# A two-layer graph network on one core: TensorE's lookup table kept in the layout of the node arrays and split while rows are made, with more steps looked up on TensorE

## The diff under test

Node n = 98 p + k now sits in the table at partition p, in the layout in which the kernel makes c and x1. The ten blocks hold 10 nodes each but the last, which holds 8, so that a step multiplies nine blocks of 480 columns and one of 384. ScalarE rounds a part of the rows and VectorE subtracts, straight from the rows in SBUF: block by block while layer 0's products come, node group by node group in layer 1. The read-back from DRAM is gone. The sources' keys are p * 16 + k // 10, computed for picked steps only. The load of x is cut into three parts and comes first, 32 instead of 42 steps are gathered from x itself, and the order of VectorE's preparation changes. Layer 0's first chunk is counted between the groups of the second. TensorE also looks up 14 steps of layer 1's first chunk and 8 steps of the 37-step chunk in both layers (172 and 179 groups, 168 each before).

```diff
-    FROM_X = 42
+    FROM_X = 32
-    NODE_GROUPS = [32, 32, 18, 10, K - 92]
+    NODE_GROUPS = [30, 30, 20, 10, K - 90]
-    SPAN = R * J
-    TP = N // SPAN
+    J = -(-K // R)
+    R_OF = [min(R, K - j * R) for j in range(J)]
+    J_ORDER = [j for j in range(J) if j != J - 2] + [J - 2]
+    KEY = 16
+    TAIL_PICKED = [PICKED, 8]
...
+        def picked_groups(layer, pair, slot):
+            j = tail_number(pair, slot)
+            if j is not None:
+                return TAIL_GROUPS[j] if j < 2 else 0
+            return 0 if (layer, slot) == (0, 0) and isinstance(pair, int) and pair == 0 else GROUPS
...
-            def load_table(layer):
-                sp.wait_ge((c_stored, x1_stored)[layer], 16 * (len(C_PARTS) - 1, len(NODE_GROUPS))[layer])
-                sp.dma_start(table_in, tables[layer]).then_inc(table_loaded, 16)
...
-            for pair, slot, t0, n in tail_chunks[:2]:
+            for pair, slot, t0, n in tail_chunks[:3]:
                 sp.wait_ge(scanned, at(0, pair, slot) - 1)
                 load_idx(0, pair, slot, t0, n)
...
+            def table_first(layer, part):                 # ScalarE
+                j0, j1 = TABLE_PARTS[layer][part]
+                for r, (a, b) in table_blocks(j0, j1):
+                    ins = act.activation(
+                        table_view(table[:, 0, :], a, b, r), rows_view((rows_sb, x1_sb)[layer], a, b, r), ACT.Copy)
+                ins.then_inc(part_made, 1)
...
                 for pair, slot, _, n in tail_chunks:      # GpSimd
-                    gather(layer, pair, slot, POOLED if tail_number(pair, slot) == 0 else n)
+                    gather(layer, pair, slot, n - (TAIL_PICKED + [0, 0])[tail_number(pair, slot)])
...
                 for g in range(GROUP):                    # TensorE
-                    for j in range(J):
+                    for j in J_ORDER:
+                        made = acc[ring][:, g, :].rearrange("p (d r) -> p d r", d=D)[:, :, 0:R_OF[j]]
                         for part in range(SPLITS):
-                            mm = pe.matmul(acc[side][:, g, :], node_wide[0:TP, side, j, g, :],
-                                           table[0:TP, part, j * W_ROW:(j + 1) * W_ROW],
+                            mm = pe.matmul(made if R_OF[j] < R else acc[ring][:, g, :], node_wide[:, ring, j, g, :],
+                                           table[:, part, j * W_ROW:j * W_ROW + R_OF[j] * D],
...
+            def table_rest(layer, part):                  # VectorE
+                dve.wait_ge(part_made, layer * len(TABLE_PARTS[0]) + part + 1)
+                j0, j1 = TABLE_PARTS[layer][part]
+                for r, (a, b) in table_blocks(j0, j1):
+                    ins = dve.tensor_tensor(
+                        table_view(table[:, 1, :], a, b, r), rows_view((rows_sb, x1_sb)[layer], a, b, r),
+                        table_view(table[:, 0, :].bitcast(fp32), a, b, r), ALU.subtract)
+                ins.then_inc(rest_made, 1)
...
-            hot_chunk(0, 0, 0, first=True)
-            take_parts(0)
-            max_chunk(0, 0, 0, T, first=True, middle=lambda: begin(0, 0, 1, T))
+            first_hot(0)
+            count_steps(0, (0, 1), 0)
+            begin(0, 0, 1)
+            for i in range(GROUPS):
+                if i:
+                    pick_step(0, 0, 1, i)
+                count_steps(0, FIRST_BATCHES_OF[i], 0)
+                if i == 1:
+                    max_chunk(0, 0, 0, T, first=True)
...
             node_stage(0)
-            take_parts(1)
+            first_hot(1)
...
+            begin(1, 0, 0)
+            for i in range(1, GROUPS):
+                pick_step(1, 0, 0, i)
             sum_ahead(0, 0, 0)
```

More of the change, by code:

```diff
@@ L126, in gnn_resnorm @@
         dst_sb = scan[:, 0, 0:STEPS].bitcast(i32)
[L127 to L130, removed]
+        key_src = scan[0:2 * KEY_ROWS, 1, 0:KEY_HALF]
+        key_k = scan[0:2 * KEY_ROWS, 1, KEY_HALF:2 * KEY_HALF]
+        key_p = scan[0:2 * KEY_ROWS, 0, STEPS + 3:STEPS + 3 + KEY_HALF]
+        key = scan[0:2 * KEY_ROWS, 0, STEPS + 3 + KEY_HALF:STEPS + 3 + KEY_HALF + KEY_HALF // 2].bitcast(i16)
+        src_nat = gath[:, 1, 0:STEPS].bitcast(i32)
+        src_main = src_nat[:, 0:(MAIN + 1) * T].rearrange("p (c t) -> p c t", t=T)[:, :, POOLED:T]
+        src_tail = src_nat[:, KEY_AT[1]:KEY_AT[1] + PICKED].unsqueeze(1)
         keep = sb("keep", [P, STEPS], bf16)
@@ L191, in gnn_resnorm @@
         w_loaded = sem("w_loaded")
-        x_loaded = sem("x_loaded")
+        x_loaded = [sem(f"x_loaded{i}") for i in range(3)]
         dst_loaded = sem("dst_loaded")
@@ L273, in rows_done, with side, picked_from @@
         def rows_done(layer, pair, slot):
[L276 to L280, removed]
+            rows_of = [POOLED, TAIL[1] - TAIL_PICKED[1]] + TAIL[2:]
+            all_tail = sum(rows_of[slot::2])
+            first = [T if (of, slot) == (0, 0) else POOLED for of in range(2)]
+            main = (PAIRS - 1) * POOLED
+            start = sum(first[of] + main + all_tail for of in range(layer)) + first[layer] - (0 if slot else FROM_X)
             j = tail_number(pair, slot)
             if j is not None:
-                return 16 * (before + main + sum(rows_of(i) for i in range(slot, j + 1, 2)))
-            return pair * (16 * POOLED) + 16 * (before + first)
+                return 16 * (start + main + sum(rows_of[slot:j + 1:2]))
+            return pair * (16 * POOLED) + 16 * start
+        def picked_groups(layer, pair, slot):
[3 more added lines that the diff above has]
+            return 0 if (layer, slot) == (0, 0) and isinstance(pair, int) and pair == 0 else GROUPS
         def group_number(layer, pair, slot):
-            return pair * (2 * GROUPS) + (layer * LAYER_GROUPS + (slot - FIRST_PE) * GROUPS)
+            return pair * (2 * GROUPS) + (layer * LAYER_GROUPS + (slot - 1 + layer) * GROUPS)
+        def side(layer, slot, i):
+            return (layer * LAYER_GROUPS + (slot - 1 + layer) * GROUPS + i) % 2
         def pe_round(layer, pair, slot):
-            return pair + (layer * PAIRS + slot)
+            return pair + (layer * (PAIRS + 1) + slot)
         def pe_chunk(layer, pair, slot):
[L296 to L302, removed]
+            return pair * 2 + (layer * LAYER_PICKED + slot - 1 + layer)
+        def picked_from(pair, slot):
+            return TAIL[1] - TAIL_PICKED[1] if tail_number(pair, slot) == 1 else POOLED
         PIECES = T * D // BANK
@@ L373, in _ @@
                 sp.dma_start(c_tiles[:, k0:k1, :], rows_sb[:, k0:k1, :]).then_inc(c_stored, 16)
[L376 to L380, removed]
+            sp.wait_ge(key_made, 9)
+            for h in range(2):
+                sp.dma_start(key_dram[:, h * KEY_HALF:(h + 1) * KEY_HALF], key[h * KEY_ROWS:(h + 1) * KEY_ROWS, :])\
+                  .then_inc(key_stored, 16)
+            sp.wait_ge(key_stored, 32)
+            load_srcs(1, 1)
             with sp.Fori(1, PAIRS) as pair:
@@ L460, in _ @@
             act.wait_ge(x_pad, 1)
[L461 to L465, removed]
+            for part, (k0, k1) in enumerate(zip(X_PARTS, X_PARTS[1:])):
+                act.dma_start(x_sb[96:112, k0:k1, :], x_full[96:112, k0:k1]).then_inc(x_loaded[part], 16)
+                act.dma_start(x_sb[112:P - 1, k0:k1, :], x_full[112:P - 1, k0:k1]).then_inc(x_loaded[part], 16)
+                if k0 < NLAST:
+                    m = min(NLAST, k1)
+                    first = (P - 1) * K
+                    act.dma_start(x_sb[P - 1:P, k0:m, :], x[first + k0:first + m, :].rearrange("(p k) d -> p k d", p=1))\
+                       .then_inc(x_loaded[part], 16)
+            def table_first(layer, part):
[4 more added lines that the diff above has]
+                ins.then_inc(part_made, 1)
+            for g, (steps, tiles) in enumerate(PRODS):
                 act.wait_ge(x_turned, g + 1)
@@ L470, in _ @@
                 act.activation(xt[:, g % 2, 0:w], ps_t[g % 2][0:2 * D, 0:w], ACT.Copy).then_inc(xt_ready, 1)
[L472 to L483, removed]
+                if steps:
+                    continue
+                if g > 1:
+                    act.wait_ge(ca_kept, 2 * (g - 1))
+                    for part in range(TABLE_AFTER[g - 2], TABLE_AFTER[g - 1]):
+                        table_first(0, part)
+                if g == len(NODE_PRODS) - 1:
+                    act.wait_ge(ca_kept, 2 * (g + 1))
+                    for part in range(TABLE_AFTER[g - 1], J):
+                        table_first(0, part)
             def widen(number, side, first=False):
@@ L491, in widen, with widen_chunk @@
                    .then_inc(widened, 1)
-            def widen_chunk(layer, pair, slot, more=True):
-                for i in range(2, GROUPS + 2 if more else GROUPS):
-                    widen(group_number(layer, pair, slot) + i, (slot + 1 + i) % 2)
+            def widen_chunk(layer, pair, slot):
+                n = picked_groups(layer, pair, slot)
```

(80 more changed lines are left out.)

276 lines of the change are left out of this document (174 added, 102 removed).

## The computation

```python
# N = 12500 nodes, D = 48 features, 212500 edges sorted by dst (self loops included)
def layer0(h, theta_w, theta_b, phi_w, phi_b, src, dst):
    phi_all = h @ phi_w.T + phi_b
    e = (h[dst] - h[src]) @ theta_w.T + theta_b + phi_all[src]
    return segment_max(e, dst)                       # 0 where a node has no edge
def layer1(h, edge, src, dst, eps):
    m = relu(h[src] + edge)
    return (1.0 + eps[0]) * h + segment_sum(m, dst)
x = layernorm(x + layer0(x, ...))
x = layernorm(x + layer1(x, edge_attr_48, src, dst, eps))
```

## Where the time went without the edit

| what | value |
|---|---|
| time, median of 3 runs | 3723.86 us (3723.52 to 3725.63) |
| profiled execution, its own time | 3727.4 us |
| its span | 3725.7 us |
| mean granted TensorE clock | 0.922 |
| TensorE busy (matmul) | 3089.4 us, 83% |
| GpSimd busy | 2744.2 us, 74% |
| VectorE busy | 2650.1 us, 71% |
| ScalarE busy | 1008.0 us, 27% |
| layer 0's gathers of c (1283) | 1226.4 us busy, 455.5 us idle ahead of them |
| layer 1's gathers of x1 and the 42 of x go by two other names; the page's group of 1325 | 1261.8 us busy, 420.8 us idle ahead of them |
| table multiplications (13440 matmuls) | 2967.5 us busy |

### One profiled run, no edit

One profiled execution on the slowest core, in us unless ns is written; L12 is line 12 of the kernel. 1 busy time (PEld: TensorE's weight loads), 2 busy tenths in 40 slices (PEclk: granted clock), 3 DMA queues, 4 the chain that ended last, 5 costly groups with the idle time before them and its releaser, 6 DMA issues.

```text
span 3725.7 us, 43628 instructions
## 1 busy us (share of the span) xinstructions
PE 3089.4 (83%) x15322; PEld 2654.8 (71%) x15322; DVE 2650.1 (71%) x4816; ACT 1008.0 (27%) x570; POOL 2744.2 (74%) x2867
## 2 busy tenths in 40 slices
PE   4799999999999999991006999999999999999600
PEld 3688888888888888880005888888888888888500
DVE  4888888888888888884234767676776767576724
ACT  2222222222222222220022333333333333333300
POOL 7777777777777777774777777777777777777667
PEclk8899999999999999995558999999999999999855
DMA  5122121212112121211132232323232323222221
GB/s 134 41 47 61 42 64 42 64 42 64 42 42 63 42 64 42 64 37 48 35 89 60 70 87 59 98 59 98 59 98 59 98 59 89 67 70 70 69 50 42
DMA packets 122854, 235.03 MB, mean 63 GB/s; under 512 B 57392, under 2 KB 104209, under 8 KB 112783
## 3 DMA queue, kind: packets, MB, share of 16 engines
q0 software_dynamic: 91200, 70.22, 12.5%
q1 hardware_dynamic: 31496, 163.26, 12.2%
q10 hardware_dynamic: 64, 0.59, 0.1%
HBM read 144.45 MB, written 89.43 MB: 63 GB/s over the span
## 4 chain that ended last, share of the span: by engine, by line
PE 17%; DVE 16%; issue 9%; POOL 8%; ACT 3%; DMA 1%; DVEq 0%; POOLq 0%; ACTq 0%
PE ps_c L691 17%; DVE scan L872 8%; POOL rows_sb L617 5%; DVE rows_sb L901 3%; DVE rows_sb L917 3%; POOL gath L550 3%; ACT node_wide L490 2%; DVE gath L960 1%; DVE ps_t L896 1%; ACT ps_hist L511 1%; ACT ps_t L511 0%; DVE mask L908 0%; DMA gath<-x_rows,idx 0%; DVE spread L1082 0%; DVE gath L924 0%
## 5 line engine op out<-in xcount | busy, mean ns | idle before, releaser
L691 PE MATMUL ps_c<-table,node_wide 125*128 125x480 f32 x13440 | 2967.5, 381 | 305.1 <-issue 200.7
L691 PEld LDWEIGHTS ps_c<-table,node_wide 125*128 125x128 f32 x13440 | 2512.2, 188 | 714.9 <-issue 217.3
L550 POOL DMA_INDIRECT gath<-x_rows,idx x1325 | 1261.8, 952 | 420.8 <-issue 402.1
L550 POOL DMA_INDIRECT gath<-c_rows,idx x1283 | 1226.4, 956 | 455.5 <-issue 384.8
L490 ACT ACTIVATE node_wide<-rows_sb 128x2560 fp32r<-128x2560 bf16 x336 | 787.9, 2346 | 2105.5 <-DVE rows_sb L901 2105.5
L917 DVE TENSOR_TENSOR rows_sb<-ps_c,mask 128x960 f32<-128x960 f32 x336 | 387.4, 1153 | 599.1 <-PE ps_c L691 590.2
L872 DVE TENSOR_TENSOR_SCAN scan<-ps_t,scan,gath 128x64 f32<-128x64 f32 (+1 forms) x2496 | 610.2, 327 | 5.9 <-ACT gath L515 4.6
L901 DVE TENSOR_TENSOR rows_sb<-ps_t,threshold 128x2560 bf16<-128x2560 int16 x336 | 501.0, 1491 | 11.7
L924 DVE TENSOR_REDUCE gath<-rows_sb 128x96 f32<-128x960 f32 x336 | 387.5, 1153 | 11.6
L617 POOL DMA_INDIRECT rows_sb<-scan_rows,end_sb x196 | 206.8, 1055 | 63.5 <-issue 62.0
L827 DVE TENSOR_TENSOR hot_both<-ps_t,dst_lo 128x1024 bf16<-128x1024 f32 x208 | 251.9, 1211 | 0.0
(11 more groups left out here) (111 smaller groups left out, 516.8 us busy)
## 6 DMA issues: line engine op xcount, KB each, us to landing
scan_rows<-scan SPq DMA_DIRECT2D x50, 1536.0 KB, 7.9
spread<-edge_attr SPq DMA_DIRECT2D x24, 1536.0 KB
srcs<-src_tenth SPq DMA_DIRECT2D x48, 448.0 KB, 4.4
gath<-x_rows,idx POOLq DMA_INDIRECT x1325
gath<-c_rows,idx POOLq DMA_INDIRECT x1283
rows_sb<-scan_rows,end_sb POOLq DMA_INDIRECT x196, 2.4
rows_sb<-c_rows SPq DMA_DIRECT2D x1, 2343.8 KB
rows_sb<-x_rows SPq DMA_DIRECT2D x1, 2343.8 KB
```

The source lines that it names most:

```text
L550: pool.indirect_dma_start(gath[:, slot, t * D:(t + 1) * D], None, table, bass.IndirectOffsetOnAxis(ap=idx[:, slot, t:t + 1], axis=0),).the ...
L691: mm = pe.matmul(acc[side][:, g, :], node_wide[0:TP, side, j, g, :], table[0:TP, part, j * W_ROW:(j + 1) * W_ROW], start=(j, part) == (0, ...
```

## A guess before measuring

Both layers were taken as bound by feeding source rows: TensorE, with VectorE, about 64 us a chunk, GpSimd's 50 gathers nearly as long. Savings of 60 + 17 + 14 - 17, given as about 72 us, made 3652 us, range 3625 to 3690.

## Timing with the edit

The edit saved 1.5% of the run time.

| | time, median (lowest to highest) | ratio to the kernel before, 95% interval |
|---|---|---|
| before, beside it on the same chip | 3724.74 us (3723.52 to 3727.39) | 1 |
| after | 3670.23 us (3667.87 to 3674.49) | 0.9854 [0.9837, 0.9871] |

A forecast was written before the change was run, and what follows sets the result against it.

The forecast's parts named there:

- 60 + 17 + 14 - 17: Layer 0 ends 60 us earlier, layer 1's first chunk saves 17, its shorter blocks 14, its tail gives back 17.
- 27 us for layer 0 and 14 for layer 1: Lookup matmuls: a 384-column block saves about 40 ns, 0.16 us a group in layer 0, 0.5 us a chunk in layer 1.
- its time for blocks that save nothing: Whole kernel: 3668 us if blocks of 384 columns save nothing.
- the way to slower: Strided 384-column output halves its matmuls' rate: about 100 ns more on four of each group's forty, near 3800 us; slower 0.05.
- The first lookup: Layer 0's start: without the read-back, TensorE's first lookup comes near 68 us, 58 earlier than 125.8.
- The layer ends about 60 us earlier: Layer 0's end: TensorE and GpSimd both finish near 1645 to 1670 us, and only 8 rows wait.
- The short chunk: 37-step chunk: four groups more on TensorE in layer 0, about 35 us; layer 1's tail about 17 us longer.
- gave back 17 us in layer 1: Layer 1's tail: chunk 37 now waits for four groups and its scan, about 17 us.
- fewer waiting rows: Layer 0's end: only 8 rows wait, where 24 were fetched after the 64-step chunk's scan before.
- Layer 1's first chunk: 50 gathers and 14 looked-up steps side by side end about 16 to 20 us sooner, relative to layer 1's start.
- The node stages stay: Node stages: no change in their time, so no term in the sum.

## Looking back

### Why the prediction was right on the whole, and where it was wrong

The time was forecast as 3652 us, between 3625 and 3690, and was 3670.2: faster, as forecast, by 54.5 us where 72 were expected. The terms of its sum, 60 + 17 + 14 - 17, make 74 and not 72. In the two profiled executions they are 45.9, 17.3, 12.5 and 12.0, and 6.4 us were lost between the layers, for which the sum had nothing.

**The main cause that the runs show is the shorter last block of the table.** With 98 nodes on a partition instead of 100, a step multiplies 384 instead of 480 columns in its last block. Padded back to 480, with all else as in the change, the kernel took 3707.4 us, 37.1 us more, at the same granted clock of 0.94. The prediction had 27 us for layer 0 and 14 for layer 1 from this, and these two terms hold, if a little large: 21.8 us in layer 0 and 11.9 in 23 chunks of layer 1, and the matmul of 384 columns averaged 337 ns against 380. But its time for blocks that save nothing, 3668 us, allowed only 16 us for both; that the measured 3670.2 lies near it is chance, as the blocks did save. The forecast of the way to slower, that an output with gaps would run at half rate, did not come about.

**The first lookup: right in direction, wrong in cause, and too large.** The prediction put layer 0's first lookup at 68 us and gave the missing read-back the credit. It came at 78.5 instead of 125.8 us. The missed 10 us are VectorE's, in two pieces of work that the sum left out. It subtracts the ten blocks of the table, most of them between the node rows: with the subtractions put off, its preparation began 4.4 us earlier (49.9 instead of 54.3 us). And the products of the 32 rows of x are kept only after the preparation, from 65.7 to 72.6 us, 4.5 us of it spent waiting for TensorE.

And the read-back was not what had held the first lookup up. With a read-back of the rows in their new layout and the whole split after it, the first lookup came at 83.3 us, since VectorE was still preparing while the data came back. In the kernel before, too, ScalarE had rounded the first of the table's two parts by 85.2 us, and VectorE came to it only at 108.4 us (ScalarE's timeline, then VectorE's):

```profile
76.58 8.57 ACT L480 ACTIVATE table<-rows_sb 125x2400 fp32r<-125x2400 f32 x2
```

```profile
108.39 8.81 DVE L946 TENSOR_TENSOR rows_sb<-rows_sb,table 125x2400 f32<-125x2400 f32 x2
121.51 0.29 DVE L896 TENSOR_SCALAR ps_t<-srcs 128x128 int32<-128x128 int32 x1 [4.30 <-ACT table L480]
```

What had held it up was for the most part VectorE's order of work: with 42 rows of x instead of 32, kept before VectorE prepares dst, the first lookup came 18.1 us later, at 96.6 us, and the kernel took 3689.2 us, 19.0 more; with the first chunk counted ahead of it, it came 14.7 us later. The old split, from 108.4 to 121.5 us, would be most of the rest.

**"The layer ends about 60 us earlier": it was 45.9.** The step took it that layer 0 follows the first lookup. But 16 us of counting for the first chunk were only moved from ahead of the first lookup to between the groups behind it, and there TensorE waited for VectorE, 10.9 us in four waits up to 140 us, beside VectorE's scan of that chunk. With the counting put back ahead, the kernel took 3666.8 us, no longer than with the change.

**The short chunk: a loss in both layers.** The prediction added four groups of TensorE to layer 0, set against them that only 8 rows are left to wait for, and gave back 17 us in layer 1. With no lookups in the 37-step chunk the kernel took 3644.8 us, 25.4 less than with the change. In layer 0 the lookups put the last lookup 37.1 us later and took 18.4 us off what follows it; in layer 1 the stretch to the last gather grew by 12.0 us against the kernel before. The larger part of layer 0's shorter ending that the prediction put down to fewer waiting rows came at a higher price in lookups; 10.6 us of it were there without these lookups, as the trace of that kernel shows, and would come from the new order of scans, counts and index loads.

**Layer 1's first chunk: the size was right.** 16 to 20 us were forecast, 17.3 measured (120.2 to 102.9 us from the first gather to the second chunk's main block). It is TensorE's nine groups, 79.0 us without a gap, that set the pace there now, and not the 50 gathers. Two parts of the change are needed for it: with the 64 rows all gathered this stretch took 111.5 us, and with the table read back and split after the node stage 124.2 us, more than before. Each was undone with the other in place, so the two do not add up.

**"The node stages stay": the stage between the layers grew by 6.4 us.** In it VectorE now subtracts between the groups, and GpSimd's row fetches beside it take longer; with the subtraction and ScalarE's part put off until the last row was normalised, the stage took 150.2 instead of 155.1 us. The other 1.5 us are not explained. GpSimd's and VectorE's timelines of the kernel after show the longest case:

```profile
1830.38 3.42 POOL L680 DMA_INDIRECT rows_sb<-scan_rows,end_sb  x1 [0.30 <-issue]
```

```profile
1830.25 2.72 DVE L854 TENSOR_TENSOR table<-x_sb,table 128x1440 fp32r<-128x1440 f32 x1
```

The fetch, 0.94 us at the median, took 3.42 us beside a subtraction of 2.72 us. The Trainium skill says on its page "SBUF — State Buffer" (section "SBUF: two separate sides") that GpSimd and VectorE share a pair of SBUF ports under an exclusive lock, and that a VectorE operation with two SBUF inputs holds up a GpSimd operation that reads SBUF. By that, the trace agrees: the subtraction has two SBUF inputs and began first, the fetch reads its row numbers from SBUF, and it waits about as long as the subtraction lasts.

**What stays open.** In layer 0, the parts undone one at a time give 23.9 us together (21.8 for the block, 18.2 for the rows of x and VectorE's order, 5.6 for the late split, 0.2 for layer 1's first chunk, less 18.8 and 3.1), and 45.9 were gained. 10.6 us of the rest are the shorter ending, read from the trace. The remaining 11 us or so would be the split in its old layout on 125 partitions and the new order of the loads, which were not tried by themselves: before the change the split alone stood on the path for 13 us (108.4 to 121.5 us).

### What to carry to other kernels

A layout that spares a few columns of a matmul on the pacing engine is worth its count of repetitions: 43 ns on each of 1404 matmuls, 60 us in all, were 37 us of the time here. When an engine's first start is moved ahead, ask of each piece of work in front whether it is gone or only moved behind: idle time removed came back in full (18.1 us of start, 18.2 us of end), work moved came back as nothing. And near a layer's end, work that is moved from one engine to another to shorten a wait must be priced against what it adds ahead of that wait (37.1 us for 18.4).

### What the runs showed of the hardware that was not expected

A GpSimd gather is held up by a VectorE operation that reads both inputs from SBUF, not by one with an input in PSUM. At the start of the kernel after, in the timeline of VectorE and GpSimd:

```profile
30.06 0.95 POOL L611 DMA_INDIRECT gath<-x,idx  x1 [0.30 <-issue]
30.65 0.61 DVE L872 TENSOR_TENSOR spread<-ps_c,bias 128x192 f32<-128x192 f32 x2
31.18 1.03 DVE L854 TENSOR_TENSOR table<-rows_sb,table 128x480 fp32r<-128x480 f32 x1
...
31.32 1.71 POOL L611 DMA_INDIRECT gath<-x,idx  x1 [0.30 <-issue]
```

The gather beside the additions from PSUM takes 0.95 us, the one that begins within the table's subtraction 1.71, and those at 33.3 and 35.4 us beside the next two subtractions 1.72 and 1.69. Two inputs in SBUF are not always needed: a gather beside an operation with a scalar and a cast, each with one input of 1661 columns in SBUF, took 1.72 us (VectorE's and GpSimd's timelines of the same kernel):

```profile
56.81 1.05 DVE L912 TENSOR_SCALAR hot_both<-scan 128x1661 int32<-128x1661 int32 x1
57.32 1.72 POOL L611 DMA_INDIRECT gath<-c_rows,idx  x1 [0.30 <-issue]
57.89 1.03 DVE L914 CAST dst_hi<-hot_both 128x1661 bf16<-128x1661 int32 x1
```

Reading 2.3 MB back in layer 1 took 9.0 us on 128 partitions, but 30.1 us on 125 partitions in the kernel before; both had the same two loads of edges issued behind them. The issue and the split that waits for it, in the kernel before and then with the read-back in the new layout:

```profile
1895.12 0.28 SPq L363 DMA_DIRECT2D rows_sb<-x_rows  x1
1925.23 8.48 ACT L480 ACTIVATE table<-rows_sb 125x2400 fp32r<-125x2400 f32 x2 [33.19 <-DMA rows_sb<-x_rows]
```

```profile
1856.48 0.32 SPq L429 DMA_DIRECT2D node_wide<-x_rows  x1
1865.53 8.61 ACT L532 ACTIVATE table<-x_sb 128x1440 fp32r<-128x1440 f32 x5 [12.35 <-DMA node_wide<-x_rows]
```

The Trainium skill's page "DMA: Bandwidth & Descriptors" (section "Why a DMA increments its semaphore by 16 and not by 1", on how many engines a DMA gets) says that a DMA is spread over the largest number of engines, up to 16, that divides its outermost dimension: 16 for 128 partitions, 5 for 125. By that the ratio would be about 3.2, an estimate from that page, and the trace agrees with 3.3.
